# Adaptive-norm block on eight cores: silu first, softmax sums in three parts, head results stacked by transfers

### Which function is being tuned?

```python
mod = (_silu(L0_c) @ L0_wmod).reshape(L0_c.shape[0], 6, 1, -1)
sa, ca, ga, sb, cb, gb = ...
h = _layernorm(x, axis=-1) * (1 + ca) + sa
x = x + ga * _L0_attn_ref(h, ...)      # 8 heads, S = 1024, latent c_q, c_kv of 32, rope part of 32
h = _layernorm(x, axis=-1) * (1 + cb) + sb
x = x + gb * _L0_ffn_ref(h, ...)       # 2 layers: local attention (window 64) and a gated MLP
...
# _L0_attn_ref
c_q = h_t @ W_DQ + b_DQ
c_kv = h_t @ W_DKV + b_DKV
q_c = (c_q @ W_UQ + b_UQ)...
k_c = (c_kv @ W_UK + b_UK)...
scores = jnp.einsum('bhsd,bhtd->bhst', q, k) * scale
attn = jax.nn.softmax(scores, axis=-1)
o = jnp.einsum('bhst,bhtd->bhsd', attn, v_c)
return o @ W_O + b_O
```

### What does the change do?

- The prologue: silu comes before the first norm's root (order table), the transfer of the query and key weights goes ahead of that of the other rows, and the weights are no longer repeated three times by ScalarE before their product: TensorE makes the product three times instead (24 and 8 small products in place of 8 and 8). The rope part of the weights is scaled by stages of its own. The copy `k2` of the keys is made by GpSimd from `k1`, no longer by ScalarE from PSUM.
- The heads: in heads 0 to 6 the eight tiles of probabilities are summed in parts of 3, 3 and 2 tiles instead of 4 and 4. GpSimd makes five additions instead of six for a head, and TensorE multiplies three added tiles with ones instead of two. Head 7 stays as it was. The parts lie in four slots used in turn.
- A head's result is multiplied by the reciprocal in one operation over 128 partitions, into `o_quads`, instead of four over 32 partitions, and four transfers of the SP queue bring it into `o_stack`. Head 7 still does four operations.
- The order of all stages (`AT`) and the PSUM banks (`BANKS`) are drawn anew. On GpSimd the gating of the down weights moves behind the heads, and the gains of both layers' up weights to earlier places among the additions.

```diff
-SUMS = [(range(0, REST), range(REST, KT))] * (H - 1) + [(range(0, 2), range(2, 4), *(range(t, t + 1) for t in range(4, KT)))]
+SUMS = [(range(0, 3), range(3, 6), range(6, 8))] * (H - 1) + [(range(0, 2), range(2, 4), *(range(t, t + 1) for t in range(4, KT)))]
+SLOTS = 4
+ADDS = [(u, n) for u in range(H) for n, part in enumerate(SUMS[u]) if len(part) > 1]
+SLOT = {which: i % SLOTS for i, which in enumerate(ADDS)}
...
-    silu=(6.50,),
-    mod_cols=(6.75,),
-    absorb_q=(9.39,),
-    turn1=(7.70, 8.40, 12.89),
...
+    silu=(7.43,),
+    mod_cols=(11.61,),
+    wq_rope=(11.70,),
+    absorb_q=(9.71,),
+    k_two=(18.02, 33.30),
+    turn1=(12.51, 13.20, 15.57),
+    gate_down=(191.10,),
+    gain_up=(53.37, 91.30),
...
-        xn, wuq3 = inside(first, 2048, NX, D), inside(first, 2048 + NX * D, H, SPLIT)
+        xn = inside(first, 2048, NX, D)
...
-        sums = inside(third, 0, 2 * 2, NQ).rearrange("p (n i) q -> p n i q", n=2)
+        sums = inside(third, 0, SLOTS, NQ)
...
-        inverse, o_stack = sb("inverse", [P, QQ]), sb("o_stack", [P, H // STACK, NQ])
+        o_quads, inverse, o_stack = sb("o_quads", [P, 2, QQ]), sb("inverse", [P, QQ]), sb("o_stack", [P, H // STACK, NQ])
...
+        def sums_read(eng, i):
+
+            if i >= 0:
+                u, n = ADDS[i]
+                if n + 1 == len(SUMS[u]):
+                    use["values_of", u].wait_full(eng)
+                else:
+                    eng.wait_ge(summed, SUMMED[u, n])
...
+            pe.wait_ge(ones_set, 1)
+            keep_warm(pe, g, banks[0].data, 13)
+
             def modulation_columns():
                 bank = use["mod_cols", 0]
                 bank.wait_free(pe)
-                pe.wait_ge(ones_set, 1)
-                keep_warm(pe, g, bank.data, 8)
                 pe.wait_ge(early_in, 16)
                 pe.wait_ge(silu_done, 1)
                 for i in range(2):
...
                 bank = use["turn1", j]
                 bank.wait_free(pe)
                 if j == 0:
-                    keep_warm(pe, g, bank.data, 6)
+                    keep_warm(pe, g, bank.data, 4)
                 for n, i in enumerate(TURNS[j]):
                     pe.wait_ge(xn_done, i + 1)
                     w = rows1(i).stop
...
             def absorb_q():
 
                 bank = use["absorb_q", 0]
-                pe.wait_ge(thrice, 1)
-                bank.wait_free(pe)
+                bank.wait_free(pe)
+                pe.wait_ge(early_in, 16)
+                keep_warm(pe, g, bank.data, 8)
+                pe.wait_ge(mla_qk_in, 16)
                 for h in range(H):
-                    pe.matmul(bank.data[0:SPLIT, h * DC:(h + 1) * DC], wuq3[:, h, :], wuk[:, h, :], start=True, stop=True)
-                for h in range(H):
-                    mm = pe.matmul(bank.data[0:DC, H * DC + h:H * DC + h + 1], wuk[:, h, :], wuq[:, h, DC:DC + 1], start=True, stop=True)
+                    for j in range(SPLIT // DC):
+                        pe.matmul(bank.data[j * DC:(j + 1) * DC, h * DC:(h + 1) * DC], wuq[:, h, 0:DC], wuk[:, h, :], start=True, stop=True)
+                    mm = pe.matmul(bank.data[SPLIT:P, h:h + 1], wuk[:, h, :], wuq[:, h, DC:DC + 1], start=True, stop=True)
                 mm.then_inc(bank.full, 1)
 
             def down_q(j):
...
                     use["query", u, j].wait_read(pe)
                 if u == 0:
                     pe.wait_ge(g.filled, FILLS)
+                    pe.wait_ge(k_two_done, 2)
                     for j in range(2):
                         use["down_k", j].wait_read(pe)
                 bank.wait_free(pe)
...
                     pe.wait_ge(sum_step, ADDED[u, n, len(part) - 2])
                 else:
                     exps_done(pe, u, part[0])
-                of = sums[:, u % 2, n, :] if len(part) > 1 else probs[:, part[0], :]
+                of = sums[:, SLOT[u, n], :] if len(part) > 1 else probs[:, part[0], :]
                 for j in range(4):
                     mm = pe.matmul(bank.data[DC * j:DC * (j + 1), sum_part], g.ones[:, 0:DC], of[:, j * QQ:(j + 1) * QQ],
                                    start=(n == 0), stop=(n == len(SUMS[u]) - 1))
                 if n == len(SUMS[u]) - 1:
                     mm.then_inc(bank.full, 1)
+                else:
+                    mm.then_inc(summed, 1)
 
             def output(stack, i):
 
...
                     keep_warm(pe, g, bank.data, 9 if i == 0 else 0)
                 pe.wait_ge(wov_gated, 1)
                 use["values_of", (stack + 1) * STACK - 1].wait_read(pe)
+                for n in range(2):
+                    pe.wait_ge(o_moved[n], 64 * len(range(n, min((stack + 1) * STACK, H - 1), 2)))
...
-            def repeat_weights():
-                act.wait_ge(mla_qk_in, 16)
-                act.activation(wuq3.rearrange("p h (n c) -> p h n c", c=DC), wuq[:, :, None, 0:DC].to_broadcast([P, H, SPLIT // DC, DC]),
-                               ACT.Identity).then_inc(thrice, 1)
+            def rope_weights():
+                act.wait_ge(rows_in, 32)
+                for c in (0, LAT):
+                    act.activation(g.bq[c + DC:c + LAT, :], bqr[c + DC:c + LAT, :], ACT.Identity, scale=QK_SCALE)
+                    act.activation(g.wq[:, :, c + DC:c + LAT], wqr, ACT.Identity, scale=QK_SCALE).then_inc(wq_rope_done, 1)
 
             def absorbed_q():
                 bank = use["absorb_q", 0]
                 bank.wait_full(act)
-                act.wait_ge(rows_in, 32)
                 for c in (0, LAT):
                     act.activation(g.wq[:, :, c:c + DC], bank.data[0:SPLIT, 0:H * DC].rearrange("p (h c) -> p h c", h=H),
-                                   ACT.Identity, scale=QK_SCALE)
-                    act.activation(g.wq[:, :, c + DC:c + LAT], wqr, ACT.Identity, scale=QK_SCALE)
+                                   ACT.Identity, scale=QK_SCALE).then_inc(wq_hi_done, 1)
                 for c in (0, LAT):
-                    act.activation(g.bq[c + DC:c + LAT, :], bqr[c + DC:c + LAT, :], ACT.Identity, scale=QK_SCALE)
-                    bias = act.activation(g.bq[c:c + DC, :], bank.data[0:DC, H * DC:H * DC + H], ACT.Identity, scale=QK_SCALE)
+                    bias = act.activation(g.bq[c:c + DC, :], bank.data[SPLIT:P, 0:H], ACT.Identity, scale=QK_SCALE)
                 bias.then_inc(bank.free, 1)
 
             def cq_hi(j):
...
                 bank = use["down_k", j]
                 bank.wait_full(act)
                 act.activation(g.k1[:, j * BANK:(j + 1) * BANK], bank.data[:, :], ACT.Identity, bias=ec("bkv")).then_inc(k_hi_done, 1)
-
-            def k_two(j):
-                bank = use["down_k", j]
-                bank.wait_full(act)
-                act.activation(g.k2[0:LAT, j * BANK:(j + 1) * BANK], bank.data[0:LAT, :], ACT.Identity, bias=ec("bkv")[0:LAT, :]).then_inc(bank.free, 1)
 
             def k_three():
 
...
                     if c == FC - 1 and grp is not GROUPS[-1]:
                         act.preload_act_table_set(EXP_LN)
 
...
+            def rope_weights_low():
+                for n, c in enumerate((0, LAT)):
+                    dve.wait_ge(wq_rope_done, n + 1)
+                    low = g.wq[2 * DC:SPLIT, :, c + DC:c + LAT]
+                    dve.scalar_tensor_tensor(out=low, in0=wqr[2 * DC:SPLIT], scalar=QK_SCALE, in1=low, op0=ALU.mult, op1=ALU.subtract)
+
             def query_weights():
 
                 bank = use["absorb_q", 0]
-                bank.wait_read(dve, but=1)
+                dve.wait_ge(wq_hi_done, 2)
                 for c in (0, LAT):
-                    for at, full in ((c, bank.data[2 * DC:SPLIT, 0:H * DC].rearrange("p (h c) -> p h c", h=H)), (c + DC, wqr[2 * DC:SPLIT])):
-                        low = g.wq[2 * DC:SPLIT, :, at:at + DC]
-                        last = dve.scalar_tensor_tensor(out=low, in0=full, scalar=QK_SCALE, in1=low, op0=ALU.mult, op1=ALU.subtract)
+                    low = g.wq[2 * DC:SPLIT, :, c:c + DC]
+                    last = dve.scalar_tensor_tensor(out=low, in0=bank.data[2 * DC:SPLIT, 0:H * DC].rearrange("p (h c) -> p h c", h=H), scalar=QK_SCALE,
+                                                    in1=low, op0=ALU.mult, op1=ALU.subtract)
                 last.then_inc(bank.free, 1)
 
             def cq_low(j):
...
             def k_low(j):
 
                 bank, cols = use["down_k", j], slice(j * BANK, (j + 1) * BANK)
-                bank.wait_read(dve, but=1)
+                dve.wait_ge((k_hi_done, k_three_done)[j], 1)
                 low = g.k1[LAT:P, cols]
                 dve.scalar_tensor_tensor(out=low, in0=bank.data[LAT:P, :], scalar=ec("bkv")[LAT:P, :], in1=low,
                                          op0=ALU.add, op1=ALU.subtract).then_inc(bank.free, 1)
...
 
                 bank = use["values_of", u]
                 dve.wait_ge(inverted, u + 1)
+                if u < H - 1:
+                    wait(dve, o_moved[u % 2], 64 * (u // 2))
```

(130 more changed lines are left out.)

226 lines of the change are left out of this document (77 added, 149 removed), and 30 rows, old and new, of tables (exps, reduce, scores, values_of).

### Where does the old version spend its time?

How to read it: one execution, slowest core, us unless ns; L and a number is a source line. 1 busy time by engine, 2 the same in 40 slices (tenths; PEclk the granted TensorE clock), 3 DMA queues, 4 the chain that set the end, 5 groups by cost and what they waited for, 6 DMA issues and landing times.

```text
span 273.2 us, 7720 instructions; the slowest of 8 cores (269.4 to 273.2 us)
## 1 busy us (share of the span) xinstructions
PE 241.8 (89%) x2833; PEld 165.2 (60%) x2833; DVE 192.6 (71%) x469; ACT 154.4 (57%) x326; POOL 150.9 (55%) x163
## 2 busy tenths in 40 slices
PE   5099879989899999979599898999989998899993
PEld 5096645546455555548347666776676686567792
DVE  0443898999999996535698999376658898834331
ACT  0656525666675665640245775854386965692262
POOL 8100543868978899994466875452515467444010
PEclk9999998999999999999989999999999999999996
DMA  6898000000000000000003101000001022010000
GB/s 147 201 309 290 20 1 0 2 4 2 2 1 2 2 4 0 2 4 2 0 0 82 37 7 39 23 2 0 4 0 41 2 61 62 1 23 2 1 20 24
DMA packets 3902, 9.76 MB, mean 36 GB/s; under 512 B 647, under 2 KB 1451, under 8 KB 3610
## 3 DMA queue, kind: packets, MB, share of 16 engines
q1 hardware_dynamic: 3722, 8.94, 12.2%
q10 hardware_dynamic: 144, 0.33, 0.4%
HBM read 6.57 MB, written 0.30 MB: 25 GB/s over the span
## 4 chain that ended last, share of the span: by engine, by line
PE 48%; DVE 18%; POOL 8%; issue 7%; ACT 4%; DVEq 0%; POOLq 0%; ACTq 0%
PE bank L781 8%; POOL third L1516 8%; PE bank L857 4%; PE bank L667 4%; PE bank L910 3%; PE bank L668 3%; PE bank L679 3%; DVE max_part L1236 3%; PE bank L922 3%; PE bank L639 2%; PE bank L874 2%; DVE first L1365 2%; PE bank L832 2%; PE bank L791 2%; DVE local_neg_max L1391 1%
## 5 line engine op out<-in xcount | busy, mean ns | idle before, releaser
L1031 ACT ACTIVATE second<-bank 128x464 f32<-128x464 f32 x80 | 40.6, 559 | 27.1 <-PE bank L668 18.5
L1236 DVE TENSOR_REDUCE max_part<-bank 116x1 f32<-116x512 f32 x80 | 49.7, 675 | 1.8 <-PE bank L639 1.7
L1516 POOL TENSOR_TENSOR third<-third,second 128x580 f32<-128x580 f32 x28 | 39.8, 1421 | 5.2 <-POOL third L1516 3.6
L1532 POOL TENSOR_TENSOR first<-first 128x512 f32<-128x512 f32 (+1 forms) x20 | 25.3, 1271 | 18.2 <-DVE first L1365 18.2
L667 PE MATMUL bank<-q,k 128*128 128x464 f16 (+1 forms) x128 | 31.0, 293 | 1.6 <-DVE max_part L1236 0.8
L781 PE MATMUL bank<-ffn,rows_hT 128*128 128x512 f32 (+1 forms) x60 | 31.7, 638 | 0.7 <-DVE rows_hT L1350 0.5
L668 PE MATMUL bank<-q,k 128*128 128x464 f16 (+1 forms) x128 | 30.7, 292 | 0.0
L1516 POOL TENSOR_TENSOR third<-second 128x580 f32<-128x580 f32 x16 | 22.9, 1428 | 14.0 <-ACT second L1031 12.2
L1539 POOL TENSOR_TENSOR first<-first,local_rinv 128x512 f32<-128x512 f32 (+1 forms) x20 | 20.6, 1044 | 9.8 <-DVE local_rinv L1386 9.3
L1546 POOL TENSOR_TENSOR local_diag<-mask,local_neg_max 128x256 bf16<-128x256 bf16 (+1 forms) x20 | 12.1, 613 | 22.6 <-DVE local_neg_max L1391 22.6
L679 PE MATMUL bank<-second,val 128*32 128x145 f32 x512 | 20.4, 291 | 0.5 <-ACT second L1031 0.4
(11 more groups left out here) (191 smaller groups left out, 538.2 us busy)
## 6 DMA issues: line engine op xcount, KB each, us to landing
ffn<-in_ffn SPq DMA_DIRECT2D x2, 1668.0 KB, 18.7
v_cross<-v_own SPq DMA_DIRECT2D x18, 130.0 KB, 2.2
mla_vo<-in_mla_vo SPq DMA_DIRECT2D x1, 644.0 KB, 8.8
first<-in_rope SPq DMA_DIRECT2D x1, 640.0 KB, 19.8
early<-in_early ACTq DMA_DIRECT2D x1, 321.5 KB, 6.7
x<-in_x_own SPq DMA_DIRECT2D x1, 320.0 KB, 6.5
first<-in_mla_qk SPq DMA_DIRECT2D x1, 260.0 KB, 9.7
wmod<-in_wmod SPq DMA_DIRECT2D x1, 256.0 KB, 7.3
```

Source lines behind the costliest of these rows:

```text
L1031: act.activation(out, of, ACT.Exp).then_inc(bank.free, 1)
L1236: dve.tensor_reduce(max_part[0:T, u % 2, t, j:j + 1], bank.data[0:T, :], AX.X, ALU.max, negate=True).then_inc(bank.free, 1)
L1516: pool.tensor_tensor(sums[:, u % 2, n, :], before, probs[:, part[k + 1], :], ALU.add).then_inc(sum_step, 1)
L1532: pool.tensor_tensor(both, both, flat(rot_sin[0:t.w, t.two, i]), ALU.add).then_inc(added[i], 1)
```

### What were the times without the change?

| | |
|---|---|
| median of 3 runs | 273.83 us (273.62 to 274.26) |
| profiled execution, its own time | 274.94 us |
| its span, slowest core (the eight: 269.4 to 273.2) | 273.2 us |
| PE (TensorE matmul) busy | 241.8 us, 89% |
| DVE (VectorE) busy | 192.6 us, 71% |
| ACT (ScalarE) busy | 154.4 us, 57% |
| POOL (GpSimd) busy | 150.9 us, 55% |
| the chain that ended last: PE, DVE, POOL, ACT | 48%, 18%, 8%, 4% |

### What happened to the run time?

New time over old: 0.9708, so faster.

The new kernel takes 265.73 us (median of 4 runs, 265.20 to 266.72) beside 273.73 us for the kernel before (the three runs of the table above and a fourth). The ratio is 0.9708, with a 95% interval of 0.9676 to 0.9741: 8.0 us or 2.9% faster.

A forecast was written before the change was run, and what follows sets the result against it. The prediction took the heads to become bound by TensorE, with GpSimd close behind. 4 us from the prologue and 4.5 us from the heads make 8.5 us: 273.8 - 8.5 = 265.3 us, range 260.5 to 270.5.

The forecast's parts named there:

- 4 us from the prologue: Prologue: with silu first and the weights' product fitting into the norm's wait, the first maxima product comes about 4 us earlier.
- 4.5 us from the heads: Heads: of 11 us off GpSimd's additions, 4.5 us kept after TensorE's 2.5 us of extra work is paid.
- 11 us off GpSimd's chain: Heads: seven of 44 additions fewer, roughly 1.6 us each with their gaps, take about 11 us from GpSimd's chain.
- nothing from the layers: The two layers: new order but the same work, 0, give or take 2 us.
- more maxima work ahead of the exponentials: Head 0: its exponentials come behind more maxima work, which may give back part of the prologue's gain; no size given.
- The price for it: Heads: seven more products with ones cost TensorE near 0.35 us each, 2.5 us.
- The one piece: Heads: VectorE's four pieces of 0.305 us become one, freeing some 6 us, but VectorE isn't what ends last there.
- the four transfers land long before a stack is projected: Heads: a head's four transfers arrive long before the stack's projection needs them; no time given.

### Why was the prediction right in its sum and wrong in its terms?

The forecast was 265.3 us, by 4 us from the prologue, 4.5 us from the heads (11 us off GpSimd's chain, of which TensorE would give back much) and nothing from the layers. Measured were 265.73 us. The sum came out by luck; its terms did not.

**The main cause of the gain: the heads' work starts 6.1 us earlier, and the new order, with the code that it was drawn for, keeps the heads from growing by it.** By the medians of the eight cores the first maxima product (TensorE's first product of keys and queries) came at 21.5 us instead of 27.6, from it to the last head's reciprocal it took 95.0 us for 94.5, and from there to the end 145.5 for 147.7. That the early start lasts isn't the prologue's doing alone. All of the change's code in the old order took 277.9 us, 1.45% more than before (interval 1.14 to 1.77%). With only the order and banks of the heads, and of the small stages laid among them, exchanged for the new ones it took 268.6 us, 2.1% less than before. That is 9.3 us between two kernels with the same operations: the first maxima product came 2.9 us earlier, and the stretch from it to the last reciprocal fell from 99.6 to 94.2 us. The new order of the layers gave another 2.8 us, to 265.73. What in the heads' order does it was taken apart only for one product, worth 3.1 us, told below.

**The prologue: the right direction, too small, and kept only in the new order.** "The first maxima product about 4 us earlier" was 6.1 us in the median core and 7.35 us on the slowest (29.92 to 22.57). There ScalarE's silu came 6.8 us earlier (13.26 to 6.42) and the turn of the first rows, which had stood behind it, 6.6 us (17.15 to 10.54). Between the turn and the first maxima product 3.7 us of products of the weights went away, but most of that was lost again in waits for the first norm and its modulation (2.04 and 1.28 us). The forecast that more maxima work ahead of the exponentials gives part of it back missed: the first exponential came only 3.5 us earlier, but the maxima that moved ahead of it are missing behind it. Whether the shift lasts depends on the order. With the new prologue alone in the old order the first maxima product came 3.7 us earlier and the exponentials at the same 37.0 us as in the new kernel, but the kernel was no faster (ratio 1.0004, interval 0.9965 to 1.0042): from the first maxima product to the last reciprocal it took 97.8 us for 94.5. In one stretch of it TensorE waited 3.13 us for VectorE and then ran with a granted clock of 0.83; moving the chain behind which it waited gave back 1.2 us, within the noise. Which waits hold most of the loss, the runs didn't settle. The new kernel with the old prologue was not run, so what the prologue is worth in the new order is known only by where the time is missing.

**GpSimd's chain: the right engine, but the heads didn't get shorter.** The prediction took seven additions off a chain of 44, called that 11 us, and kept 4.5 us. In the kernel before the chain that ended last runs through GpSimd only at the end of the heads, fifteen additions in a row from 99.1 to 122.7 us; over all heads the additions waited 13.1 us for exponentials and 5.5 us for one another. By the order table three of the seven that fell away lie in those fifteen, which at 1.6 us each is an estimate of 4.8 us. Sums in three parts alone in the old order gave nothing (275.0 us, two runs, beside 274.3): GpSimd waited 5.5 us for TensorE's products to free the slots of its sums and 6.8 us more for exponentials. In the new order the shorter chain is worth 3.1 us: with sums in 4 and 4 put back the kernel took 268.8 us, and ScalarE waited 10.5 us for GpSimd's additions, 0.7 us in the new kernel. So the mechanism held where the order let it, with 3.1 us for the 4.5, but as growth of the heads that was avoided and not as shorter heads. The price for it was somewhat oversized: the 56 added instructions of products with ones raised their group's busy time from 6.5 to 7.8 us; where 24 of them stand in a row they take 0.88 us, by which 56 would take 2.1 us (an estimate), not 2.5.

**The one piece: the step that missed.** The prediction set the 6 us of VectorE's time to nothing, as VectorE wasn't what ended last from 100 to 122 us, and said that the four transfers land long before a stack is projected. The stretch was chosen badly: between 50 and 100 us VectorE was busy 48.4 of 50 us in the kernel before, and the chain that ended last ran through VectorE for most of the time from 63.4 to 74.3 us, four pieces included (start us, us, what):

```profile
63.36 0.69 DVE q L1230
64.06 0.21 DVE o_stack L1259
...
64.91 0.31 DVE o_stack L1259
...
66.98 2.99 DVE max_part L1236 x5
```

With four pieces put back the new kernel took 269.8 us, 4.1 us more. And the transfers are harmless only if the order hides them: in the old order the one piece cost 4.9 us (ratios 0.9965 without it and 1.0145 with it), TensorE stood 2.82 us at the first stack's product, and moving nothing but this product and its addition took the ratio to 1.0031, 3.1 us less. In the new order the fourth head's result is there at 91.4 us and the first stack's product comes at 100.3; in the old order they were at 92.8 and, after the wait, 96.6. The last stack still waits 1.2 us in the new order. The page of the Trainium skill "DMA: Bandwidth & Descriptors" (Anatomy of one DMA — SWDGE (gpsimd) path) puts a nearly constant 2.0 us on a transfer, for the path by GpSimd's queue. These came from the SP queue and landed in 1.8 us (median of 28, of 18 KB each); the stack waits for that and for the issues of four in a row, 2.4 us.

**The layers: "0, give or take 2 us" was a little short.** From the last reciprocal to the end the median core took 145.5 us for 147.7, and with only the layers' old order and banks put back the time went from 265.73 to 268.57 us while this stretch went back to 147.5.

So the sum was right because its misses offset each other: the prologue's shift was larger than forecast (6.1 us for 4) and the layers gave 2.8 us where none was forecast, while the 4.5 us of the heads did not come (they took 0.5 us more): by the medians 6.1 - 0.5 + 2.2 = 7.8 us. The three parts (3.1 us) and the one piece (4.1 us) only kept the heads at their old length. These worths don't add up one by one: each was measured with the others in place, and the same part is a loss in one order and a gain in the other.

### What carries over to other kernels?

When two engines are each busy more than nine tenths of a stretch (here TensorE and VectorE, 48.3 and 48.4 of 50 us), the work taken off one of them is worth what the fixed order lets the others do with it: forecast an edit and its order together, and judge an edit in the old order only as that. Before replacing engine copies by transfers, look how soon their reader comes in its queue: the same edit cost 4.9 us with the reader soon behind, 3.1 us of them by that reader's place alone, and gave 4.1 us in an order that hid them. And a gain at the start of a stage isn't a gain at its end until the trace shows that nothing with work of its own waits in between.

### What did the runs show of the hardware?

**Small operations of VectorE can take as long as GpSimd's beside them.** The timeline of the new kernel, the gating chain and the additions side by side:

```profile
72.74 1.43 POOL L1553 TENSOR_TENSOR third<-second 128x580 f32<-128x580 f32 x1
72.78 1.54 DVE L1352 SCALAR_TENSOR_TENSOR mag<-mod 128x128 f32<-128x128 f32 x1
74.25 1.43 POOL L1553 TENSOR_TENSOR third<-third,second 128x580 f32<-128x580 f32 x1
74.35 1.41 DVE L1353 TENSOR_SCALAR mag<-mag 128x128 f32<-128x128 f32 x1
75.75 1.40 POOL L1553 TENSOR_TENSOR third<-second 128x580 f32<-128x580 f32 x1
75.79 1.51 DVE L1354 SCALAR_TENSOR_TENSOR mod<-sgn,mag 128x128 f32<-128x128 f32 x1
...
78.31 0.36 PE L689 MATMUL bank<-q,k 128*128 128x464 f16 x1 [2.06 <-DVE q L1255]
```

The same operations on 128x128 elements took 0.29 us (two inputs) and 0.23 us (one) where no addition was under way. Here each begins while an addition runs and ends within 0.15 us of its end. TensorE then waits 2.06 us for VectorE, and its granted clock is 0.84 from 74 to 82 us. The Trainium skill, "SBUF — State Buffer" (Who interferes with whom), says that an operation of VectorE with two inputs in SBUF, or in a two-port mode, and one of GpSimd that reads SBUF take a shared pair of ports in turn, whole instructions at a time; the trace agrees, and the maxima, which read PSUM, keep their 0.68 us.

The kernel before shows the other side of it, the same chain beside additions that are 0.17 us apart and not 0.08:

```profile
70.34 0.29 DVE L1323 SCALAR_TENSOR_TENSOR mag<-mod 128x128 f32<-128x128 f32 x1
70.39 1.52 POOL L1516 TENSOR_TENSOR third<-second 128x580 f32<-128x580 f32 x1 [0.17 <-POOL third L1516]
70.66 1.33 DVE L1324 TENSOR_SCALAR mag<-mag 128x128 f32<-128x128 f32 x1
...
72.03 0.29 DVE L1325 SCALAR_TENSOR_TENSOR mod<-sgn,mag 128x128 f32<-128x128 f32 x1
72.08 1.52 POOL L1516 TENSOR_TENSOR third<-third,second 128x580 f32<-128x580 f32 x1 [0.17 <-POOL third L1516]
```

Here every second operation starts in the gap and takes 0.29 us, and the addition that begins behind it takes 1.52 us instead of 1.41, so it is GpSimd that waits. The durations are the same on all eight cores. That the narrower gap makes the difference is likely but not shown, since no run changed it alone.

**A short stop of TensorE costs more than its length.** After the 2.82 us at the transfers the products of 464 columns started 0.39 us apart and not 0.20, that is at 1.2 and not 2.4 GHz, up to 99.9 us. The mean granted clocks of the eight cores are 0.946 to 0.971 in the new kernel and 0.948 to 0.989 in the kernel before: the new one is faster with the lower clock.

**Four products with 32 columns each side by side.** The product of the weights took 2.7 and 1.0 us as 16 instructions with 96 columns of weights, whose loads took 280 ns each, and 16 with 32. As 48 and 16 instructions with 32 columns of weights each, in four groups of columns, it was done in 0.7 us:

```profile
L621 PE MATMUL bank<-first 128*32 128x32 f32 x48 | 0.7, 199 | 0.0
L622 PE MATMUL bank<-first 128*32 128x1 f32 x16 | 0.7, 173 | 0.0
```

Twice as many instructions in a fifth of the time: the two groups ran at the same time, a new product every 0.01 us on average.
